# Second attention by head and 256 queries, with the last dense layer inside its block

## The chip, the cores and the metric

The kernel runs on all 8 cores of one Trainium2 chip, each with its own half of the tokens of one of four sequences; the cores don't talk to each other. The metric is the device time of the slowest core in microseconds. Three runs of the kernel before gave 798.05, 801.15 and 802.83 us, median 801.15.

## The reference, cut to what matters

The reference is two transformer layers in a row on `x` of shape (4, 1024, 256). The first attention is sparse and isn't touched. What follows it is

```
x = x + attn_b(layernorm(x))            # 16 heads over 4 key heads, 16 wide
x = x + ffn(layernorm(x))               # ternary weights, relu squared, 640 hidden

q, k, v = (x*cw) @ Wq, x @ Wk, x @ Wv
qk = q @ k.T * scale + slope[head] * -|i - j|
qk = where(|i - j| <= 32 or i < 64 or j < 64, -1e9, qk)
out = softmax(qk) @ v @ Wo + bo
```

Each core computes 512 queries against all 1024 keys (its own 512 first, the other half behind them).

## The kernel before

**Operands.** The queries and keys of the second attention are split into three bf16 parts, which stand in rows of one 128-row operand together with rows for the distance term and two rows for the negated row maximum. So one bf16 product of `Q` and `Kb` (or `Ka`, for keys behind the query) gives the finished scores; small products with an identity add the band that is left out (`Dk`, `Dq`) and its corners (32 columns each). `project_b` computes queries and keys, writes them to DRAM (`qbd`, `kbd`) and SyncE (SP) loads them back in the operand's layout (`b_queries`, `b_keys`, `b_operands`, lines 2264 to 2293). `b_tables` loads the band tables and the distance rows.

**A unit** is one of four key heads, with the four query heads that share it and all 512 queries. `B_MAX` (line 2195) lists 32 banks of 512 scores, queries on partitions, of which VectorE takes the maximum. `split_max` joins the halves and splits the maximum in two bf16 parts; TensorE turns them (`turn_max`), ScalarE copies them (`take_max`), and SP writes them by two DMAs into the operand's two rows (`max_rows`, line 2335). Only then can the unit's 32 score banks (`B_BANKS`: 8 key tiles by 4 heads, keys on partitions, 512 queries each) be computed: ScalarE takes the exponential of each, and TensorE multiplies it with the values (`values`, line 2415: four heads by 512 columns for one key tile).

**Order.** `b_stream` writes it out: all 32 maxima of unit 0 stand ahead of the first score, the maxima of unit u+1 are spread over unit u's scores, one per score, and end 7 scores (`B_AHEAD`) ahead of the next unit, the turned maximum 5 ahead. Every engine walks this list. Scores go through two PSUM banks in turn (3 and 4), maxima and outputs through a ring of three, output sums through banks 5 and 6. Score k waits for exponential k-2; the values of a key tile are issued two scores behind its last score.

**Loads.** At the end of `project_b` SP issues unit 0's own keys and queries, writes the other half's keys and waits for that. In `attention_b` SP loads unit 0's other keys, then units 1 and 2, then waits for unit 0's maxima; unit 3's tables and operands follow when unit 0's values are done.

**The last dense layer** is a block of its own behind the attention (`dense_stage` with the tag `attb`, line 1730 on, two pairs of 128-row tiles): it turns the attention output (L1788), projects it (L1796), adds it and the bias (L1902, L1906), normalises (L1910 to L1927, the root by ScalarE's Sqrt and a Newton step), turns the rows (L1807), computes 640 hidden columns (L1817), relu (L1874), square (L1936), second product (L1828), add (L1941) and writes out (L1775). The sparse attention has the same layer for its own tiles inside its block (`PairDense`), where the root is computed on GpSimd by a power and eight small steps (L1668 to L1681).

Of the kernel before, what the change touches and what calls it, by code (L numbers as in the profile page):

```python
# [22 lines left out]
BF16 = mybir.dt.bfloat16  # L23
# [4 lines left out]
N, D = 1024, 256  # L28
# [1936 lines left out]
def project_b(nc, sems, G, I, S):  # L1965


    with ExitStack() as ctx:
# [36 lines left out]
        with nc.Block() as block:  # L2005
            @block.sync
            def _(sp):
# [5 lines left out]
                for f in range(2):  # L2013
                    sp.wait_ge(dve.sem, dve.at(0, f"l{f}"))
                    sp.dma_start(S["qbd"][:, f * P:f * P + P, :].rearrange("s p t -> p s t"),
                                 split[:, f]).then_inc(s_wq[f], 16)
# [5 lines left out]
                sp.wait_ge(s_wq[0], 16)  # L2022
                b_queries(sp, S, G["B"], 0)
                write_keys(1)
                sp.wait_ge(s_wk[1], 16)
                sp.wait_ge(s_wq[1], 16)
# [166 lines left out]
B_BANKS = [(kt, g) for kt in range(QT) for g in range(GB)]  # L2193
B_MAX = [(qt, g, kh) for kh in range(2) for qt in range(OT) for g in range(GB)]
NSB = len(B_BANKS)
NMAX = len(B_MAX)
B_OUT = ("rcp", "mul")
NBUF_B = 3

B_AHEAD = 7  # L2200


def b_stream():

    plan = [(-1, "max", 0, j) for j in range(NMAX)] + [(-1, "turn max", 0, 0)]
    for u in range(1, UB):
        lo, hi = NSB * (u - 1) - B_AHEAD, NSB * u - B_AHEAD
        plan += [(max(-1, lo + j * (hi - lo) // NMAX), "max", u, j) for j in range(NMAX)]  # L2210
        plan.append((hi + 2, "turn max", u, 0))
    plan += [(NSB * (u + 1) + 3, "O", u, 0) for u in range(UB)]
    return sorted(plan, key=lambda e: e[0])


B_PLAN = b_stream()
B_RING = [e[1:] for e in B_PLAN if e[1] != "turn max"]


def b_buffers(m, sems):  # L2220
# [3 lines left out]
        "Q": [m.sb(f"B_Q{p}", [P, GB, HALF], BF16) for p in R],  # L2224
# [3 lines left out]
        "Dk": [m.sb(f"B_Dk{p}", [P, 2, 3, GB, P], BF16) for p in R],  # L2228
        "Dq": [m.sb(f"B_Dq{p}", [P, 2, GB, P], BF16) for p in R],
# [6 lines left out]
B_CONSTANTS, B_TABLES, B_LOADS = 2 + 3 * NBUF_B, 4, 9  # L2236


def b_constants(sp, I, BB):

    bf = lambda name: I[name].bitcast(BF16)
    for name, src in (("identb", "identb"), ("corners", "b_corners")):
        sp.dma_start(BB[name][:], bf(src)).then_inc(BB["s_c"], 16)
    for p in range(NBUF_B):

        sp.dma_start(BB["Q"][p][RB_ROWS:P], bf("zero_rows")[0:P - RB_ROWS].rearrange("r (g t) -> r g t", g=GB)).then_inc(BB["s_c"], 16)
        sp.dma_start(BB["Kb"][p][RB_MAX:P], bf("b_kb_rows")).then_inc(BB["s_c"], 16)
        sp.dma_start(BB["Ka"][p][RB_MAX:P], bf("b_ka_rows")).then_inc(BB["s_c"], 16)


def b_tables(sp, I, BB, u):
# [3 lines left out]
    sp.dma_start(BB["Q"][p][RB_MAX:RB_ROWS].rearrange("r g t -> r (g t)"),  # L2255
                 bf("b_q_rows")[un].rearrange("u r g t -> (u r) (g t)")).then_inc(BB["s_tab"][p], 16)
    sp.dma_start(BB["Dq"][p][:].rearrange("p z g k -> p (z g k)"),
                 bf("b_dq")[un].rearrange("u p z g k -> (u p) (z g k)")).then_inc(BB["s_tab"][p], 16)
    for half in range(2):
        lo = 64 * half  # L2260
        sp.dma_start(BB["Dk"][p][lo:lo + 64].rearrange("p z s g q -> p (z s g q)"),
                     bf("b_dk")[un, lo:lo + 64].rearrange("u p z s g q -> (u p) (z s g q)")).then_inc(BB["s_tab"][p], 16)


def b_queries(sp, S, BB, u):

    p, un = u % NBUF_B, bass.ds(u, 1)
    qd = S["qbd"].rearrange("s (h d g) t -> s h d (g t)", h=HB, g=GB)
    row = 0
    for n in (3, 2, 1):  # L2270
        sp.dma_start(BB["Q"][p][row:row + DB * n].rearrange("r g t -> r (g t)"),
# [15 lines left out]
def b_operands(sp, S, BB, u):  # L2287

    b_queries(sp, S, BB, u)
# [4 lines left out]
def attention_b(nc, sems, G, I, S):  # L2294


    with ExitStack() as ctx:
        m = Mem(nc, ctx)
        BB = G["B"]
        Q, Kb, Ka, V, Dk, Dq, identb, corners = (BB[x] for x in ("Q", "Kb", "Ka", "V", "Dk", "Dq", "identb", "corners"))  # L2300
# [3 lines left out]
        mx = m.sb("B_max", [P, 2, GB, OT])  # L2304
        mj = m.sb("B_max_joined", [P, GB * OT])
        mxs = m.sb("B_maxsplit", [P, 2, GB * OT], BF16)
        mT = m.sb("B_maxT", [GB * OT, 2, P], BF16)
        osb = m.sb("B_out_cols", [P, 2, GRP])
        och = m.sb("B_out_rows", [P, 2, OT * GB, DB + 1])
        orc = m.sb("B_weights", [P, 2, OT * GB])  # L2310
        psum = m.ps("B_psum")
        ident, VBr, att = G["ident"], G["VB"], G["ATTB"]
        turned = psum[:, 7, :].bitcast(BF16)
        c0, c1 = corners[:, 0], corners[:, 1]

# [3 lines left out]
        s_st = sems("b_scores_ready")  # L2319
        s_p = sems("b_probs_ready")  # L2320
        s_pv = sems("b_probs_used")
        s_r = sems("b_ring_filled")
        s_rf = sems("b_ring_read")
        s_x = sems("b_turned_ready")
        s_xf = sems("b_turned_read")
        s_oc = sems("b_out_cols_ready")
        s_m = sems("b_max_rows_loaded")
        chain = Steps(sems("b_max_steps"), ["join", "hi", "lo"])
        outs = Steps(sems("b_output_steps"), list(B_OUT))
        RING = 3  # L2330
        ring_at = {e: n + 1 for n, e in enumerate(B_RING)}

        with nc.Block() as block:
            @block.sync
            def _(sp):
                def max_rows(u, p):

                    sp.wait_ge(s_xf, u + 1)
                    for s in range(2):
                        sp.dma_start(Q[p][RB_MAX + s:RB_MAX + s + 1].rearrange("r g (t q) -> r (g t) q", q=P),  # L2340
                                     mT[:, s, :]).then_inc(s_m, 16)


                b_keys(sp, S, BB, 0, "Kb", HALF, N, BB["s_other"])
                for u in range(1, NBUF_B):
                    b_operands(sp, S, BB, u)
                max_rows(0, 0)
                for u in range(UB):
                    if u + 1 < UB:
                        max_rows(u + 1, (u + 1) % NBUF_B)  # L2350
                    if u + NBUF_B < UB:

                        sp.wait_ge(s_pv, NSB * (u + 1))
                        b_tables(sp, I, BB, u + NBUF_B)
                        b_operands(sp, S, BB, u + NBUF_B)

            @block.tensor
            def _(te):
                def add(out, stationary, moving, start=False):
                    return nc.tensor.matmul(out, stationary, moving, start=start, stop=True, skip_group_check=True)  # L2360

                def max_scores(p, j, out):

                    qt, g, kh = B_MAX[j]
                    q = Q[p][:, g, P * qt:P * qt + P]
                    if kh == 0:
                        c = P * qt
                        last = add(out[:, 0:c + P], q, Kb[p][:, 0:c + P], True)
                        if c + P < HALF:
                            last = add(out[:, c + P:HALF], q, Ka[p][:, c + P:HALF])  # L2370
                        last = add(out[:, c:c + P], identb[:], Dq[p][:, min(qt, 1), g, :])
                        if qt:
                            last = add(out[:, c - 32:c], identb[:], c1)
                        if qt < OT - 1:
                            last = add(out[:, c + P:c + P + 32], identb[:], c0)
                    else:
                        last = add(out, q, Kb[p][:, HALF:N], True)
                        if qt == 0:
# [400 lines left out]
```

## Time and profile before

| what | us |
|---|---|
| profiled execution, its own time | 797.79 |
| its span (slowest core, 4) | 796.3 |
| last stage of projection to first products of the second attention | 605 to 613 |
| 32 maxima of unit 0, then wait for the first score | 613 to 638.9 |
| scores and values of four units | 638.9 to 754.6 |
| last outputs and end of block | 754.6 to 758 |
| last dense layer and output | 758 to 796.3 |

Times within the span count from its start. The profile names engines as PE (TensorE matmuls), PEld (its weight loads), DVE (VectorE), ACT (ScalarE), POOL (GpSimd) and SPq (SP's issue of DMAs). A product's duration includes some 160 ns in which the next product already runs, so the pace is read from start to start. An fp32 product stands as two instructions.

### The profile page before, as it was taken

The numbers are of one execution on the slowest core, as the hardware profiler recorded it, in microseconds if no ns is written. First come the engines' busy times: TensorE is split into PE (matmuls) and PEld (weight loads), VectorE is DVE, ScalarE is ACT, GpSimd is POOL, SyncE is SP. The second block draws the span as 40 slices with busy tenths as digits, with TensorE's granted clock in tenths as the row PEclk, the third lists the DMA queues.
The fourth block names the chain that finished last, engine by engine and source line by source line (L and its number), as shares of the span: only waits on it lengthen the run. The fifth ranks groups of instructions, "written<-read, shape, count | busy, mean of one in ns | idle before, by whom it ended". The sixth has DMA issues, their size and how long they took to land. (4 is left out here: it accounts for less than half of the span.)

```text
span 796.3 us, 19463 instructions; the slowest of 8 cores (791.0 to 796.3 us)
## 1 busy us (share of the span) xinstructions
PE 648.3 (81%) x6434; PEld 354.4 (45%) x6452; DVE 468.3 (59%) x944; ACT 377.9 (47%) x718; POOL 153.8 (19%) x407
## 2 busy tenths in 40 slices
PE   2981769988899889999899998885573799998667
PEld 2430445544556445564444443442532355453246
DVE  3473776687776987759787760101453977772042
ACT  1232023633654557546467777763241056666611
POOL 1045012324343223322122222422000000000000
PEclk9885555766999999999899999998876699999969
DMA  7767529231323224203022000003602202000000
GB/s 176 141 143 133 84 54 241 46 62 31 65 32 59 48 35 64 36 1 49 2 36 37 2 2 3 2 2 69 129 11 85 69 2 67 27 2 1 1 0 27
DMA packets 43625, 41.36 MB, mean 52 GB/s; under 512 B 11378, under 2 KB 38780, under 8 KB 42890
## 3 DMA queue, kind: packets, MB, share of 16 engines
q1 hardware_dynamic: 43466, 40.09, 24.9%
q8 instruction: 56, 0.92, 0.5%
q14 instruction: 39, 0.32, 0.2%
q0 software_dynamic: 64, 0.04, 0.1%
HBM read 29.19 MB, written 5.77 MB: 44 GB/s over the span
## 5 line engine op out<-in xcount | busy, mean ns | idle before, releaser
L1225 ACT ACTIVATE A_probs<-A_psum 128x512 f32<-128x512 f32 x384 | 216.1, 598 | 141.8 <-PE A_psum L1009 138.1
L1313 DVE TENSOR_REDUCE A_max<-A_psum 128x1 f32<-128x768 f32 (+6 forms) x172 | 175.7, 1044 | 49.6 <-PE A_psum L1009 48.9
L1009 PE MATMUL A_psum<-A_Q,A_K 114*128 114x512 bf16 x288 | 102.3, 397 | 9.4 <-ACT A_probs L1225 5.8
L1009 PE MATMUL A_psum<-A_K,A_Q 112*128 112x512 bf16 (+8 forms) x384 | 98.9, 353 | 10.6 <-DVE A_max L1313 7.9
L2512 DVE TENSOR_REDUCE B_max<-B_psum 128x1 f32<-128x512 f32 x128 | 80.8, 685 | 22.6 <-PE B_psum L2360 19.0
L2494 ACT ACTIVATE B_probs<-B_psum 128x512 f32<-128x512 f32 x128 | 71.9, 596 | 43.7 <-PE B_psum L2360 43.1
L1009 PE MATMUL A_psum<-A_probs,Vf 128*32 128x256 f32 (+1 forms) x1280 | 83.2, 380 | 3.7 <-POOL A_probs L1471 1.6
L1471 POOL TENSOR_SCALAR_AFFINE_SELECT A_probs<-A_probs 128x256 f32<-128x256 f32 (+1 forms) x96 | 49.0, 514 | 168.7 <-ACT A_probs L1225 165.3
L1009 PEld LDWEIGHTS A_psum<-A_probs,Vf 128*32 128x32 f32 x1280 | 35.8, 113 | 42.4 <-issue 30.0
L2360 PE MATMUL B_psum<-B_Kb,B_Q 128*128 128x512 bf16 (+3 forms) x118 | 43.2, 366 | 12.2 <-PEq L2005 10.2
L1009 PEld LDWEIGHTS A_psum<-A_K,A_Q 96*128 96x128 bf16 (+3 forms) x384 | 31.2, 103 | 49.3 <-issue 37.6
L1300 DVE TENSOR_REDUCE A_max<-A_psum 128x8 f32<-128x1024 f32 x32 | 38.8, 1220 | 15.9 <-PE A_psum L1009 15.6
L1009 PE MATMUL A_psum<-A_causal_q,A_identb 128*128 128x128 bf16 (+2 forms) x216 | 46.4, 251 | 0.0
L2360 PE MATMUL B_psum<-B_Q,B_Kb 128*128 128x512 bf16 (+3 forms) x120 | 39.6, 335 | 5.5 <-ACT B_probs L2494 4.5
L1009 PEld LDWEIGHTS A_psum<-A_Q,A_K 114*128 114x128 bf16 x288 | 25.3, 99 | 38.0 <-issue 28.7
L2360 PE MATMUL B_psum<-B_corners,B_identb 128*128 128x32 bf16 x256 | 36.9, 182 | 1.4 <-ACT B_probs L2494 1.0
L2417 PE MATMUL B_psum<-B_probs,B_V 128*32 128x512 f32 x256 | 34.1, 604 | 3.4 <-ACT B_probs L2494 3.4
L1398 DVE RECIPROCAL A_weights<-A_out_rows 128x24 f32<-128x24 f32 x32 | 9.5, 296 | 46.0 <-ACT A_out_rows L1245 46.0
L1009 PE MATMUL A_psum<-A_Kc,A_Qc 64*128 64x16 bf16 (+3 forms) x512 | 18.1, 184 | 22.5 <-PEq L306 17.4
L1485 POOL TENSOR_TENSOR A_weights<-A_weights,GT 128x24 f32<-128x24 f32 x32 | 8.2, 255 | 137.3 <-DVE A_weights L1398 137.3
L1009 PEld LDWEIGHTS A_psum<-A_causal_q,A_identb 128*128 128x128 bf16 x216 | 20.9, 102 | 27.1 <-issue 7.7
L2360 PEld LDWEIGHTS B_psum<-B_Kb,B_Q 128*128 128x128 bf16 x128 | 12.7, 99 | 37.8 <-issue 35.4
(294 smaller groups left out, 1010.7 us busy)
## 6 DMA issues: line engine op xcount, KB each, us to landing
qd<-p_split SPq DMA_DIRECT2D x8, 384.0 KB, 7.9
A_Q<-qd SPq DMA_DIRECT2D x16, 192.0 KB
B_Dk<-in_b_dk SPq DMA_DIRECT2D x8, 384.0 KB
A_Q<-qd SPq DMA_DIRECT2D x16, 128.0 KB
A_Qc<-qd SPq DMA_DIRECT2D x8, 192.0 KB
A_KW<-A_K SPq DMA_DIRECT2D x12, 120.0 KB, 4.7
X<-in_x SPq DMA_DIRECT2D x4, 256.0 KB, 4.5
rope_q<-in_rope_q SPq DMA_DIRECT2D x1, 1024.0 KB, 14.3
```

Of the source, the lines that this page charges most:

```text
L1009: return nc.tensor.matmul(out, stationary, moving, start=start, stop=True, skip_group_check=True)
L1225: nc.scalar.activation(probs[:, e % NP, :], src, ACT.Exp, scale=SCALE_A).then_inc(s_ar, 1)
L1300: op = nc.vector.reduce_max(mx[:, 0, i].rearrange("p g t -> p t g"), src.rearrange("p (t g k) -> p t g k", t=2, g=GA), AX)
L1313: op = nc.vector.reduce_max(dst, src, AX)
L1398: nc.vector.reciprocal(orc[:, n % 2], och[:, n % 2, :, :, DA]).then_inc(s_rcp, 1)
L1471: nc.gpsimd.affine_select(part, part, pattern=[[0, g], [1, P]], base=0, channel_multiplier=-1, compare_op=ALU.is_ge, fill=0.0).then_inc(s_ ...
L1485: nc.gpsimd.tensor_tensor(orc[:, z], orc[:, z], gate, ALU.mult).then_inc(outs.sem, 1)
L2360: return nc.tensor.matmul(out, stationary, moving, start=start, stop=True, skip_group_check=True)
L2417: last = nc.tensor.matmul(psum[32 * g:32 * g + 32, 5 + u % 2, :], V[p][:, kt, :], probs[:, (GB * kt + g) % NP, :], start=(kt == 0), stop=True,
L2494: nc.scalar.activation(probs[:, k % NP, :], psum[:, 3 + k % 2, :], ACT.Exp, scale=SCALE_B).then_inc(s_p, 1)
L2512: nc.vector.reduce_max(mx[:, kh, g, qt:qt + 1], src, AX).then_inc(s_rf, 1)
```

## The change

A unit is cut in two steps of 256 queries each: eight steps (`B_STEPS`), 16 maxima (`B_MAX`, by key half c, query tile t and head) and 16 score banks (8 key tiles by 2 pairs of heads, 256 queries each) per step. Band and corner tables are joined (`Dj`, 192 wide) so that one product adds both; the two lower bf16 parts for the even heads stand in `Dl`. `qbd` is laid out by query half, written by four DMAs instead of two and read in 6 per head instead of 3.

One list, `make_b_plan`, orders all engines' work. Scores and turned maxima go through a ring of four PSUM banks, output sums through one bank, maxima and outputs through a ring of three. The values of two key tiles follow three scores behind (`B_LAG`). The maxima of step n+1 end 7 scores ahead of it, the turned maximum 4.5 ahead. All of unit 0's other keys are loaded in `project_b`, and the first product waits for all 15 loads. SP issues unit 1's operands first, unit 2's behind the second max rows, unit 3's tables and operands behind the fourth.

The last dense layer's separate block is gone. `TileDense` does it per 128-row tile within the same list (`LAST`), in two pairs: tiles 0 and 1 (queries done at the seventh step) start 9 scores before the end, with the root on GpSimd; tiles 2 and 3 follow the last outputs, with the root by ScalarE, whose table is loaded ahead. The bias is added to the residual rows by GpSimd at the block's start.

```diff
-B_BANKS = [(kt, g) for kt in range(QT) for g in range(GB)]
-B_MAX = [(qt, g, kh) for kh in range(2) for qt in range(OT) for g in range(GB)]
+QH = 2 * P
+B_STEPS = [(u, qh) for u in range(UB) for qh in range(2)]
+B_BANKS = [(kt, gp) for kt in range(QT) for gp in range(2)]
+B_MAX = [(c, t, g) for c in range(2) for t in range(2) for g in range(GB)]
+B_AHEAD, B_LAG = 7, 3
+LAST = [(-9, "datt", 0), (-8.9, "datt", 1), (-6, "dproj", 0), (-5.9, "dproj", 1), (-5.8, "dstat", 0), (-5.7, "droot", 0),
+        (-5.6, "dnorm", 0), (0.5, "drows", 0), (0.6, "drows", 1), (2.4, "dhid0", 0),
+        (3.6, "dhid1", 0), (3.7, "dhid2", 0), (3.8, "dsq0", 0), (3.81, "dsq1", 0), (3.82, "dsq2", 0),
+        (4, "datt", 2), (4.1, "datt", 3), (4.2, "dhid0", 1), (4.3, "dhid1", 1), (4.4, "dsq0", 1), (5, "dproj", 2),
+        (5.1, "dproj", 3), (5.2, "dhid2", 1), (5.3, "dstat", 1), (5.31, "dsq1", 1), (5.32, "droot", 1), (5.33, "dnorm", 1),
+        (5.34, "dsq2", 1), (5.4, "dlayer", 0), (7, "drows", 2), (7.1, "drows", 3), (7.3, "dlayer", 1)]
+LAST += [(8 + t + 0.1 * c, F_TAGS[c], t) for t in (2, 3) for c in range(6)] + [(12, "dlayer", 2), (13, "dlayer", 3)]
+def make_b_plan():
+    plan = [(-40 + j, "max", 0, j) for j in range(NMAX)] + [(-2, "turn max", 0, 0)]
+    for n in range(NSTEP):
+        lo = NSB * n
+        plan += [(lo + k, "score", n, k) for k in range(NSB)]
+        plan += [(lo + 4 * i + 3 + B_LAG + 0.2, "values", n, i) for i in range(4)]
+        plan.append((lo + NSB - 1 + B_LAG + 0.3, "cols", n, 0))
+        plan.append((lo + NSB - 1 + B_LAG + (2.4 if n < NSTEP - 1 else 1), "O", n, 0))
+        plan.append((lo + NSB - 1 + B_LAG + (3.4 if n < NSTEP - 1 else 1.5), "weigh", n, 0))
+        if n:
+            first = lo - NSB - B_AHEAD
+            plan += [(max(0, first) + j * (lo - B_AHEAD - max(0, first)) / NMAX + 0.5, "max", n, j) for j in range(NMAX)]
+            plan.append((lo - B_AHEAD + 2.5, "turn max", n, 0))
+    plan += [(NBANK + at, tag, x, 0) for at, tag, x in LAST]
+    plan.append((NBANK + 2.45, "root table", 0, 0))
...
-                sp.wait_ge(s_wq[0], 16)
-                b_queries(sp, S, G["B"], 0)
                 write_keys(1)
+                sp.wait_ge(s_wq[0], 32)
+                for qh in range(2):
+                    b_queries(sp, S, G["B"], 0, qh)
                 sp.wait_ge(s_wk[1], 16)
-                sp.wait_ge(s_wq[1], 16)
+                b_keys(sp, S, G["B"], 0, "Kb", HALF, N, G["B"]["s_ld"][0])
+                sp.wait_ge(s_wq[1], 32)
...
-                b_keys(sp, S, BB, 0, "Kb", HALF, N, BB["s_other"])
-                for u in range(1, NBUF_B):
-                    b_operands(sp, S, BB, u)
-                max_rows(0, 0)
...
+                b_operands(sp, S, BB, 1)
+                for n in range(NSTEP):
+                    max_rows(n)
+                    if n == 1:
+                        b_operands(sp, S, BB, 2)
+                    if n == 3:
+                        sp.wait_ge(s_pv, NSB * 2)
+                        b_tables(sp, I, BB, 3)
+                        b_operands(sp, S, BB, 3)
...
+                    if j == 0 and qh == 0:
+                        te.wait_ge(s_ld[p], 16 * (B_LOADS * (u // NBUF_B + 1) + (3 if p == 0 else 0)))
...
-            attention_b(nc, m.sem, G, I, S)
-        dense_stage(nc, m.sem, G, I, S, G["XR"], G["ATTB"], OT, PER, "attb", "w_o", "b_o", out)
+            attention_b(nc, m.sem, G, I, S, out)
```

## Rows read from the trace of the kernel before

**Rows 1.** Busy time by stage: us, PE, PEld, DVE, ACT, POOL, clock, DMA share, GB/s.
```profile
612.70:634.00 21.30, 16.88 (x91) 7.70 (x92) 20.69 (x41) 0.00 (x0) 0.77 (x3) 0.66 0.27 65
...
662.90:692.90 30.00, 28.27 (x266) 14.38 (x270) 21.71 (x39) 18.61 (x35) 0.30 (x1) 1.00 0.22 62
...
729.40:754.80 25.40, 19.52 (x166) 8.02 (x166) 1.12 (x3) 16.76 (x33) 0.00 (x0) 1.00 0.01 2
...
758.00:796.30 38.30, 28.43 (x112) 23.08 (x112) 13.08 (x36) 7.09 (x13) 0.00 (x0) 0.82 0.04 14
```
**Rows 2.** Timeline, first maxima to first score: start, us, engine, line, idle before.
```profile
613.01 0.27 PE L2360 MATMUL B_psum<-B_Kb,B_Q 128*128 128x128 bf16 x1 [10.25 <-PEq L2005]
...
613.92 19.23 DVE L2512 TENSOR_REDUCE B_max<-B_psum 128x1 f32<-128x512 f32 x32
...
634.59 1.28 ACT L2478 ACT_TABLE_LOAD   x1 [30.85 <-PE B_psum L2426]
...
638.89 0.10 PEld L2360 LDWEIGHTS B_psum<-B_Q,B_Kb 128*128 128x128 bf16 x1 [0.25 <-issue]
```
**Rows 3.** Timeline of SP's issues at the seam of the two blocks.
```profile
605.11 0.66 SPq L2010 DMA_DIRECT2D kbd<-pb_ksplit  x1
612.71 1.83 SPq L2282 DMA_DIRECT2D B_Kb<-kbd  x3
```
**Rows 4.** Timeline of TensorE within a unit, with its pace from start to start.
```profile
646.17 0.38 PE L2360 MATMUL B_psum<-B_Kb,B_Q 128*128 128x512 bf16 x1
646.38 0.22 PE L2360 MATMUL B_psum<-B_Dq,B_identb 128*128 128x128 bf16 x1
646.44 0.18 PE L2360 MATMUL B_psum<-B_corners,B_identb 128*128 128x32 bf16 x1
646.47 0.27 PE L2360 MATMUL B_psum<-B_Q,B_Ka 128*128 128x256 bf16 x1
...
646.87 1.06 PE L2417 MATMUL B_psum<-B_probs,B_V 128*32 128x512 f32 x8
647.87 0.39 PE L2360 MATMUL B_psum<-B_Kb,B_Q 128*128 128x512 bf16 x1
```
**Rows 5.** Timeline in the last unit, and its last value products.
```profile
746.88 0.86 PE L2360 MATMUL B_psum<-B_Q,B_Kb 128*128 128x512 bf16 x2 [0.68 <-ACT B_probs L2494]
...
753.55 1.06 PE L2417 MATMUL B_psum<-B_probs,B_V 128*32 128x512 f32 x8 [1.14 <-ACT B_probs L2494]
```
**Rows 6.** Timeline of a turned maximum, its DMAs, and the next unit's first score.
```profile
662.91 0.28 PE L2426 MATMUL B_psum<-B_identb,B_maxsplit 128*16 128x128 bf16 x2
...
664.89 1.14 SPq L2340 DMA_DIRECT2D B_Q<-B_maxT  x2
...
668.48 0.39 PE L2360 MATMUL B_psum<-B_Q,B_Kb 128*128 128x512 bf16 x1
```
**Rows 7.** Landing of the max rows' DMAs, all eight (line L2340).
```profile
DMA to landing us min/median/max: 1.6/1.7/1.9
```
**Rows 8.** Timeline of the first load for unit 3.
```profile
668.65 0.32 SPq L2255 DMA_DIRECT2D B_Q<-in_b_q_rows  x1
```
**Rows 9.** Busy time in a stretch behind these loads (columns as in rows 1).
```profile
676.00:684.00 8.00, 7.70 (x77) 4.04 (x76) 5.77 (x10) 4.96 (x10) 0.00 (x0) 1.00 0.19 64
```
**Rows 10.** Timeline of the last dense layer.
```profile
764.57 0.69 DVE L1902 TENSOR_TENSOR X_rolled<-attb_psum,X_rolled 128x512 f32<-128x512 f32 x1 [6.99 <-PE attb_psum L1796]
...
770.10 1.09 PE L1807 MATMUL attb_psum<-ident_f,attb_xn 128*128 128x128 f32 x4 [3.34 <-DVE attb_xn L1927]
...
784.15 8.80 PE L1828 MATMUL attb_psum<-wproj,attb_hidden 128*128 128x256 f32 x40
```
**Rows 11.** Timelines: a 128-row tile's hidden products; a root on GpSimd, first and last.
```profile
499.02 0.70 POOL L1668 TENSOR_TENSOR pd_rstd<-pd_var,pd_power 128x2 f32<-128x2 f32 x1 [0.76 <-DVE pd_var L1657]
...
502.28 0.20 POOL L1681 TENSOR_TENSOR pd_rstd<-pd_rstd,pd_scratch 128x2 f32<-128x2 f32 x1
...
562.35 2.47 PE L1817 MATMUL att_psum<-att_xnT,wfc 128*128 128x128 f32 x20 [0.71 <-ACT att_xnT L1867]
```

More of the change, by code:

```diff
@@ L2220, in b_buffers @@
+B_PLAN = make_b_plan()
+B_ACT_RING = ("score", "turn max", "datt", "drows", "dhid0", "dhid1", "dhid2")
+B_DVE_RING = ("max", "O", "dproj", "dlayer")
+BA_ITEMS = [e[1:] for e in B_PLAN if e[1] in B_ACT_RING]
+BD_ITEMS = [e[1:] for e in B_PLAN if e[1] in B_DVE_RING]
 def b_buffers(m, sems):
@@ L2410, in values @@
-                def values(u, p, kt):
-                    te.wait_ge(s_p, NSB * u + GB * kt + GB)
-                    if kt == 0:
-                        wait(te, s_oc, u - 1)
-                    for g in range(GB):
-                        last = nc.tensor.matmul(psum[32 * g:32 * g + 32, 5 + u % 2, :], V[p][:, kt, :],
-                                                probs[:, (GB * kt + g) % NP, :], start=(kt == 0), stop=True,
-                                                skip_group_check=True)
-                    last.then_inc(s_pv, GB)
@@ new lines, in values @@
+                def values(n, i):
+                    u, qh = B_STEPS[n]
+                    te.wait_ge(s_ar, a_at["score", n, 4 * i + 3])
+                    if i == 0:
+                        te.wait_ge(s_v, u + 1)
+                        wait(te, s_oc, n)
+                    for kt in (2 * i, 2 * i + 1):
+                        for g in range(GB):
+                            pr = probs[:, (NSB * n + 2 * kt + g // 2) % NP, QH * (g % 2):QH * (g % 2) + QH]
+                            last = nc.tensor.matmul(psum[32 * g:32 * g + 32, ACC, 0:QH], V[u % NBUF_B][:, kt, :], pr,
+                                                    start=(kt == 0), stop=True, skip_group_check=True)
+                    last.then_inc(s_pv, 4)
@@ L2543, in _ @@
-                due = []
-                for n, (tag, u, i) in enumerate(B_RING):
-                    while tag == "O" and due:
-                        output(*due.pop(0))
-                    ve.wait_ge(s_r, n + 1)
-                    src = psum[:, n % RING, :]
-                    if tag == "O":
-                        take(u, src)
-                        due += [(u, step, n + 1) for step in B_OUT]
-                        continue
-                    if i == 0 and u:
-                        ve.wait_ge(chain.sem, chain.at(u - 1, "lo"))
-                    maximum(i, src)
-                    if due:
-                        output(*due.pop(0))
-                    if i == NMAX - 1:
-                        split_max(u, n + 1)
```

552 lines of the change are left out of this document (357 added, 195 removed).

## The prediction

> **What bounds the kernel now.** I read the busy time by stage first, then the timeline at each seam between stages, then SP's own timeline, and last the busy time of short stretches for the DMA. The change touches the last 190 us only, which fall into four stages [rows 1]. From 612.7 to 638.9 nothing of the softmax runs: VectorE reduces 32 banks back to back in 19.23 us, 0.60 us each, until 633.2, and then the maximum takes its way through PE, ACT and SP to the first score at 638.9 [rows 2]. In a unit of 30.0 us the PE is busy for 28.3, VectorE for 21.7, ScalarE for 18.6 [rows 1], so the PE is the bound, but not at its peak: its durations overlap, and the work itself is less (below). In the last unit neither PE (19.5 of 25.4) nor ScalarE (16.8) is full: they wait for each other over two banks, 0.68 us at a time [rows 1, 5]. The last dense layer is a chain with idle ends: 41.7 us from the last value products' end at 754.6 [rows 5] to the end of the span.
>
> **Start of the block.** Before, the first product ran at 613.0, held by the write of the other keys, which was issued at 605.1 behind the query loads; SP came out of its wait for it at 612.7 [rows 2, 3]. Now that write goes ahead of the query loads (issue at about 604.6), the six query loads take SP 6 x 0.6 = 3.7 us to 609, and three key loads of 1.83 us stand at the end [rows 3]: the block can start at 611. But the first product now waits for these three as well, and they queue behind the queries. The queries' bytes, with that write, needed until shortly before 612.7 before; issued some 2 us later they should be there by 613.5, and the keys about 1.5 behind them, an estimate. I take 615.0 for the first product, 2 later than before; bounds 0 (the loads spread better) and +4 (each queues in full behind the other). Its price for unhidden loads is the whole shift, as nothing else is ready. The tables' fifth DMA is issued in the dense stage ahead, where SP waits anyway: nothing.
>
> **To the first score.** 16 maxima instead of 32: -9.6 us [rows 2]. The rest of the way (split 1.0 and turning up to 634.6, table load 1.28, copy, two DMAs; 638.9 - 633.2 = 5.7 us) stays. First score: 638.9 + 2 - 9.6 = 631.3. Not all of this is gain: the maxima of step 1, and those that were done in that wait, now stand among the scores.
>
> **Work of the PE from the first score.** Pace from start to start: 512 columns 0.215 us, 128 columns 0.055, 32 columns 0.03, one group of values 1.00 [rows 4]. The columns are the same before and after. A step's scores: 16 x 0.213 and, in four banks on the diagonal, 320 columns of joined table and 256 of lower parts (0.24 each), and 0.1 of corners: 4.5. Its maxima: 16 x 0.213, 8 x 160 columns (0.53), 0.25 of corners: 4.2. Values: four groups, 4.0 (two half groups with weights of their own could cost 0.1 more each; nothing taken). Turning the maximum 0.2 [rows 6], 0.28 with its latency, two output transposes 0.27 (an estimate from the four of the dense layer, 1.09 at half clock [rows 10]). So eight steps cost 36 + 32 + 3.3, and seven sets of maxima 29.4: 100.7. Dense work ahead of the last values (two tiles turned, projected, turned): 0.5 + 1.8 + 0.5 = 2.8. Sum 103.5.
>
> **Stalls of the PE.** By the same pace a unit's work before is 26.9 (scores 9.6, maxima 8.6, values 8.0, rest 0.7) against 30.0 measured [rows 1]: 3.1 lost, and 27 against 17.5 in the last. Four banks and a lag of three let PE run ahead of ScalarE, which the two banks forbade. But VectorE has 16 x 0.61 + 1.0 for the split + 1.0 for the output (an estimate: three small operations with their waits, as the split's) = 11.8 us of a step of 13.2, over three banks as before, so some of it stays. Bounds for a step are 0 and 1.6 (as before); I take 0.8 for each of six steps: 4.8. The first step holds 22 maxima (16 in nine scores): VectorE needs 14.5, the PE 14.2, so 1 us, and the PE comes out of an idle 4.9 us. The clock then matters: after the idle stretch ahead of 613 it was granted in half (mean 0.66 over the first 21 us, [rows 1]); 1 us more for it. Last step: ScalarE has 23 exponentials of some 0.53 (16.76 / 33 is 0.51, [rows 1]) and four copies, 14, the PE about 15, no loss there.
>
> **Handing over the maximum.** Before: turned at 662.91, copied behind two exponentials, two issues from 664.89, the second 0.57 later and 1.7 to its landing: 667.2, for a score at 668.48 [rows 6, 7]. After: four scores, five maxima and one value group cover it, 1.0 + 1.5 + 1.0 = 3.5 us, against 0.9 + 0.6 + 1.7 = 3.3 at best and 4.3 as before. It is seven handovers, not three. Bounds for one are -0.2 (hidden) and +0.8; the 0.8 of a step above holds it. One is worse: the fifth max rows are issued some 14 us after the fourth's, behind unit 3's tables and operands. The same loads, begun at 668.65, still ran at 684, 15 us and more, and from 676 on at a share of only 0.19, that is about three engines of sixteen [rows 8, 9]. With 17 us and the issues before them they would now land some 20 us after the turned maximum, and the score needs its row at 17.5: 2 us; bounds 0 and 5. The Trainium skill, "DMA: Bandwidth & Descriptors", section "Queues, rings and completion order", says that each DMA engine takes its descriptors in the order of its ring, whichever DMA they belong to. By it the small DMA waits for the large one on the few engines that both use; the trace agrees as far as the share of 0.19 tells, but shows no such pair at once. If it were not so, the 2 us would be 0.
>
> **The last values.** For tiles 0 and 1, from the end of projection: add and statistics 2.2, root on GpSimd 502.48 - 499.02 = 3.5 [rows 11], normalise 0.9: 6.6 us, with five scores and two value groups, 3.3 us, to cover it. PE then stands in front of the transposes, and the last values stand behind those; ScalarE is still at its last exponentials for 1.5 of it. Cost 2, bounds 0 and 3.5. So the last values end at 631.3 + 103.5 + 4.8 + 2 + 2 + 2 = 745.6 (before: 754.6).
>
> **The tail.** PE work from there: hidden of tiles 0 and 1 at 2.3 each (2.47 with latency, [rows 11]) 4.6, output 0.3, tiles 2 and 3 turned 0.5, projected 1.8, four second products at 8.8 / 4 = 2.2 [rows 10] 8.8, rows turned 0.5, hidden 4.6: 21.1. It has one gap: from the projection of tiles 2 and 3 to their normalised rows it took 770.1 - 764.6 = 5.5 before [rows 10], now without the bias' 0.8 about 4.9, under a third hidden part (0.5) and a second product (2.2): 2.2. Sqrt's table load (1.28) is hidden beneath the hidden products of tile 0; without that cover it would cost its 1.28. End: last add and DMA, 796.3 - 792.95 = 3.3 [rows 10]. Sum 26.6; I take 27, against 41.7. A block seam, a table load, the bias and most waits are gone. If the clock falls in the gap as it did (0.82 in this stage, [rows 1]), 3 more.
>
> **Sum.** 745.6 + 27 = 772.6 for the span, against 796.3: -23.7. With the 1.5 between span and own time (797.79) it is 774.1; the median of the runs stands 3.4 above that execution: 777.5, and I say 777. For the likeliest case alone 768 to 787.
>
> **Rivals.**
> - *The stalls stay.* If VectorE over three banks, not the two score banks, made the PE wait, steps cost 15 us as half a unit does now, and the last unit's pace stays at 0.84 per bank: +0.8 x 6 and +4 to +5, 787. For it: VectorE's 11.8 of 13.2. Against: each of the last unit's waits is on ScalarE, with no maxima at all [rows 5].
> - *All overlaps.* Loads in time, no stall, no handover seen: -2 -4.8 -2 -2: 766. Against it: seven handovers with cover equal to their length.
> - *Slower: the handover decides.* If the PE gets no cover, since it has run up to four banks ahead and has nothing of its list left to do, each costs its whole 4.3 to 5.7 us [rows 2, 6]. Seven at 5 us are +35, less what is in the sum: 808. It is slower from 3.9 us lost at each of seven (24 us of gain and the 4 that a measurement can tell). For it: the cover is shorter than before (3.5 against 5.6). Against it: maxima of the following step already stand in that stretch.
> - *Slower by the clock.* The PE would lose the full clock in its many short waits over four banks. At half clock a step of 13.2 becomes 26; two steps lost are +26: 803. Against it: 1.00 in the second unit and in the last with gaps of 0.68 us twice in every four banks [rows 1, 5]. The Trainium skill, "TensorE: Matmul & The Clock Gate", section "A second HAM failure mode: psum-queue depth-cycling", says that short idles between groups that cycle PSUM banks make the clock go up and down. This trace disagrees, with 1.00 in a stage of just that kind.
>
> **Numbers.** Forecast 0.60; stalls stay 0.19; all overlaps 0.10; handover 0.05; clock 0.02; the remaining 0.04 is a change that gives back its gain in small mishaps, within 0.5% (4 us, what a measurement can tell from no change). So faster 0.89, same 0.04, slower 0.07. Range 764 to 791.
>
> **What would show it.** First product near 615 and first score near 631; a run of 16 maxima of about 9.6 us; steps of about 14 us with a PE busy over 0.93; ScalarE's waits on the PE in the last step gone; one wait for max rows at the fifth step; the last value products near 746, a gap of about 2 us ahead of the turned rows of tile 2, span 773. Wrong would be: steps of 15 us or more (stalls), a PE gap ahead of every step's first score (handover), a clock under 0.9 between them, or a first product behind 619.

## The result, and the profile after

The changed kernel took 785.69 us in the median (782.86 to 789.2), the kernel before 799.89 beside it. The ratio is 0.983, 95% interval 0.981 to 0.986: 1.7% faster, where 3% was forecast. The time lies in the range of 764 to 791. (In some executions one die is slower than the other, at a lower clock; the times and ratios given here leave these out.) The span of the profiled core was 785.3 us, against 796.3.

That core, core 6, is the slowest for a reason outside the change: it came to the first write of keys for the second attention at 596.65, the other seven between 588.1 and 593.5. So the stages are compared below as medians over the eight cores, each read from the timelines (columns in us; "last keys" is the issue of the other half's key write, a step goes from its first exponential to the next step's, the last one to the end of the last value products):

| | before | forecast | after |
|---|---|---|---|
| last keys' write to first product | 8.0 | 10.4 | 11.0 |
| first product to first exponential | 26.6 | 17.0 | 17.3 |
| first exponential to last value products | 114.9 | 114.3 | 121.6 |
| from there to the end | 41.6 | 27 | 26.1 |
| span, median of the cores | 793.5 | 772.6 (one core) | 778.8 |

Three of the four lines came out within a microsecond of the forecast; the third is 7.3 us too long, and holds the miss (the forecast's 114.3 counts from the first score, which stands some 0.7 ahead of the first exponential, so that the miss is nearer 8). By steps it is, after: 16.8, 14.1, 14.0, 17.1, 14.5, 14.1, 13.9, 17.5. The forecast's own terms, laid on the same marks, give 15.7, 13.9, 13.9, 15.9 (its end waits for the fifth max rows), 13.9, 13.9, 12.3 and 14.7. (Its sum had 13.1 of work in every step before the last. By these marks the first step holds three value groups and the last five, 1.0 each; and the first holds 22 maxima, the seventh ten, 0.26 each.) The excess is in four places: +1.1 in the first step, +1.2 in the fourth with +0.6 in the fifth, +1.6 in the seventh, +2.8 in the last.

The busy time of stretches in the changed kernel, core 6: first maxima, steps 1, 3, 4 and 8, and the tail (columns as in [rows 1]):

```profile
620.50:631.00 10.50, 8.25 (x48) 4.17 (x48) 9.63 (x16) 0.00 (x0) 0.30 (x2) 0.71 0.17 55
637.80:654.60 16.80, 16.50 (x146) 8.28 (x144) 14.31 (x26) 9.55 (x17) 0.00 (x0) 0.93 0.01 2
668.70:682.70 14.00, 14.00 (x150) 7.92 (x146) 10.58 (x21) 9.59 (x19) 0.29 (x1) 1.00 0.03 7
682.70:700.20 17.50, 14.43 (x146) 7.75 (x144) 11.96 (x24) 9.45 (x20) 0.00 (x0) 0.94 0.41 101
743.00:759.30 16.30, 13.15 (x132) 7.06 (x129) 3.56 (x12) 9.94 (x21) 2.25 (x9) 1.00 0.00 1
759.30:785.30 26.00, 21.38 (x138) 18.92 (x138) 10.14 (x33) 7.26 (x20) 0.00 (x0) 1.00 0.06 21
```

A plain step (the third) has the PE busy throughout, at full clock, and VectorE for 10.58 of 14.00: the waits over two banks of [rows 5] are gone. The fourth step has much the same PE work, 14.4, and 3.1 us of idle time; the DMA share of 0.41 says what else is going on. The tail has 21.4 of PE work in 26.0, against 28.4 in 38.3 in [rows 1]. Part of that is the clock, 1.00 where it was 0.82: 0.18 of 38.3 is some 7 us, an estimate, of the 15.5 that the tail gained.

The timelines of the changed kernel, core 6: SP's issues at the start of the block, the first product, VectorE's first maxima, the first score, and VectorE in step 1:

```profile
609.08 0.66 SPq L2010 DMA_DIRECT2D kbd<-pb_ksplit  x1
609.84 3.69 SPq L2293 DMA_DIRECT2D B_Q<-qbd  x6
613.62 2.14 SPq L2304 DMA_DIRECT2D B_Kb<-kbd  x3
...
620.54 0.26 PE L2502 MATMUL B_psum<-B_Kb,B_Q 128*128 128x128 bf16 x1 [13.31 <-DMA B_Kb<-kbd]
621.37 9.65 DVE L2689 TENSOR_REDUCE B_max<-B_psum 128x1 f32<-128x512 f32 x16 [3.99 <-PE B_psum L2502]
636.64 0.58 PE L2502 MATMUL B_psum<-B_Q,B_Kb 128*128 128x512 bf16 x1 [4.38 <-DMA B_Q<-B_maxT]
638.34 0.69 DVE L2689 TENSOR_REDUCE B_max<-B_psum 128x1 f32<-128x512 f32 x1 [6.49 <-PE B_psum L2502]
639.63 6.18 DVE L2689 TENSOR_REDUCE B_max<-B_psum 128x1 f32<-128x512 f32 x10 [0.60 <-PE B_psum L2502]
646.12 3.08 DVE L2689 TENSOR_REDUCE B_max<-B_psum 128x1 f32<-128x512 f32 x5 [0.31 <-PE B_psum L2502]
```

The write of the last keys now stands ahead of the query loads (before: behind them, [rows 3]), and three key loads end the queue; the first product waits for those, 11.5 us behind the write on this core. The first maxima take 9.65 for 16 instead of 19.23 for 32 [rows 2]. Then VectorE is idle for 6.49 while the maximum travels, and has 22 maxima to do behind it.

### The profile page after: what moved, and what is told of

Its sections match the earlier page's. It is cut to its first block and busy times, and to the rows that moved or that the text cites. A ratio compares the mean times of both kernels' runs of the same rounds, so it can differ in the third digit from the quotient of the medians.

```text
span 785.3 us, 19965 instructions; the slowest of 8 cores (774.0 to 785.3 us)
## 1 busy us (share of the span) xinstructions
PE 641.9 (82%) x6580; PEld 357.4 (46%) x6580; DVE 469.8 (60%) x971; ACT 380.9 (49%) x736; POOL 158.0 (20%) x418
## 5 line engine op out<-in xcount | busy, mean ns | idle before, releaser
L2502 PE MATMUL B_psum<-B_Kb,B_Q 128*128 128x512 bf16 (+2 forms) x160 | 48.1, 325 | 13.6 <-DMA B_Kb<-kbd 13.3
L1300 DVE TENSOR_REDUCE A_max<-A_psum 128x8 f32<-128x1024 f32 x32 | 38.7, 1219 | 16.8 <-PE A_psum L1009 16.5
L2502 PE MATMUL B_psum<-B_Q,B_Kb 128*128 128x512 bf16 (+1 forms) x112 | 40.0, 371 | 9.4 <-DMA B_Q<-B_maxT 9.2
L2577 PE MATMUL B_psum<-B_probs,B_V 128*32 128x256 f32 x512 | 34.3, 385 | 0.2 <-ACT B_probs L2642 0.2
L1009 PE MATMUL A_psum<-A_KW,A_Q 112*64 112x128 bf16 x512 | 24.8, 250 | 6.3 <-DMA A_KW<-A_K 5.8
L2502 PEld LDWEIGHTS B_psum<-B_Kb,B_Q 128*128 128x128 bf16 x160 | 15.9, 101 | 29.6 <-issue 26.9
```

What stands on the lines that cost most here:

```text
L1300: op = nc.vector.reduce_max(mx[:, 0, i].rearrange("p g t -> p t g"), src.rearrange("p (t g k) -> p t g k", t=2, g=GA), AX)
L2577: last = nc.tensor.matmul(psum[32 * g:32 * g + 32, ACC, 0:QH], V[u % NBUF_B][:, kt, :], pr, start=(kt == 0), stop=True, skip_group_check=True)
```

## Experiments

Each is the changed kernel with one edit, and its ratio is to the kernel before, which was run on the same chip beside it. The changed kernel itself stands at 0.9834, with 0.0026 either way; a single edit worth 2 us (0.0025) can't be told from it by the time. So the verdict on an edit rests on the stage that it touches, on all eight cores, where the pace of the plain steps repeats to 0.1 us. Step lengths are medians over the cores.

**The attention alone, the old dense stage behind it.** `LAST` is empty, the dense stage of the kernel before follows the block.

> The attention part of the change alone: the last dense layer runs in its own block behind it, as before the change. Theory (the gain is the tail's): first score to last values falls from the 120.8 to 124 us per core of the changed kernel by the 2.8 us of dense products and the 2.5 us wait for normalised rows, to about 116 to 118, against 115 before; the tail from the last values is again 41.7 us against 26. So it costs some 10 us of the change's 14 and runs at about 796, a ratio of 0.995 to before. Rival (the attention itself carries half of the gain, and the dense work inside costs what it saves): 790 or less, ratio 0.985.

Measured: 792.36 us, ratio 0.9941 (0.9921 to 0.9962). First exponential to last values took 116.6, from there to the end 40.5. So of the 1.66% gained, 0.6% (4.7 us) is the attention's and 1.1% (8.6 us) the interleaved dense work's. The first step is 17.1 here too: its excess has nothing to do with the dense work. The last step is 11.4, and with the dense work 17.5, that is 6.1 more, where 4.8 was forecast (2.8 of products, 2 of waiting). The split is not quite clean: the third step is 15.7 here where it was 14.0, for a late landing of the fourth max rows that comes back below, and the third to the fifth together are 0.4 longer than in the changed kernel.

**Rows of tiles 0 and 1 behind the last values.**

```diff
-(0.5, "drows", 0), (0.6, "drows", 1)
+(2.35, "drows", 0), (2.36, "drows", 1)
```

> The turning of tile 0's and 1's normalised rows stands behind the last value products instead of ahead of them. Theory: TensorE waited 2.7 us for these rows while the last exponentials had long ended; the last values move forward by about 2.5 us, and the rows are ready by then or soon after, so the end moves by 1.5 to 2.5 us. Rival: the last outputs aren't what the end hangs on, TensorE has 21 us of dense products to do anyway and the time moves by less than 0.7 us, as the wait for the rows only comes later.

Measured: 785.31 us, ratio 0.9859 (0.983 to 0.9889), not distinguishable from the changed kernel by time. The last step fell from 17.5 to 13.8, the tail rose from 26.1 to 28.0: 1.8 us less in sum, and the median span 776.5 against 778.8. The PE's timeline in the changed kernel, core 0, and then in this one, core 0:

```profile
745.01 1.08 PE L2334 MATMUL B_psum<-ident_f,e_xn 128*128 128x128 f32 x4 [2.71 <-DVE e_xn L2413]
746.02 1.94 PE L2577 MATMUL B_psum<-B_probs,B_V 128*32 128x256 f32 x16
```
```profile
747.89 1.07 PE L2577 MATMUL B_psum<-B_probs,B_V 128*32 128x256 f32 x16 [0.89 <-ACT B_probs L2642]
749.71 0.73 PE L2334 MATMUL B_psum<-ident_f,e_xn 128*128 128x128 f32 x4 [0.75 <-DVE e_xn L2413]
750.84 1.13 PE L2347 MATMUL B_psum<-e_xnT,wfc 128*128 128x128 f32 x8 [0.40 <-ACT e_xnT L2663]
```

In the changed kernel the PE waits 2.71 for the normalised rows, and then turns them and does the last values at half clock: 1.08 and 1.94 instead of 0.73 and 1.07. With the rows behind, the wait falls into three parts of 0.89, 0.75 and 0.40, and the clock stays. So the wait was forecast well (2) and its consequence, 1.2 us of half clock on five of the eight cores, was not. What the edit gains is mostly the clock; the wait itself is 2.0 in sum, 0.7 less than it was. By core it shows plainly: last step and tail together took 42.3 on the three cores that kept their clock and 43.7 or more on the five others, and 41.8 with the edit.

**Unit 3's tables a step sooner.**

```diff
-                    if n == 3:
+                    if n == 2:
                         sp.wait_ge(s_pv, NSB * 2)
                         b_tables(sp, I, BB, 3)
+                    if n == 3:
                         b_operands(sp, S, BB, 3)
```

> Unit 3's tables are issued one step sooner, behind the third max rows; its operands stay behind the fourth. Theory: the fourth step took 16.6 us and not 14.0, since the fifth max rows queue behind 17 DMAs on shared DMA engines; with the five large tables gone from that queue it takes 14.0 to 14.5, and the clock doesn't fall there on any core: 2.5 us, on cores whose clock fell 4. Rival (the operands alone are what blocks, as they use few DMA engines for 10 us): still 15.5 or more. Second rival: the tables now delay the fourth max rows and the third step gets what the fourth loses.

Measured: 782.01 us, ratio 0.9801 (0.9782 to 0.982). The fourth step is 14.2 on each of the eight cores, where it was 16.6 to 17.5, and the fifth 14.0 instead of 14.5; no other step changed by more than 0.6. That is 3.3 us in the two: the 2 that the forecast had priced and most of the 1.8 that came on top. SP's issues around the fifth max rows in the changed kernel, core 6, with the first score that they release:

```profile
681.99 1.05 SPq L2283 DMA_DIRECT2D B_Dl<-in_b_dl  x1
683.08 0.60 SPq L2281 DMA_DIRECT2D B_Dj<-in_b_dj  x1
...
684.36 3.82 SPq L2293 DMA_DIRECT2D B_Q<-qbd  x6
688.22 1.82 SPq L2304 DMA_DIRECT2D B_Ka<-kbd  x3
690.09 1.82 SPq L2304 DMA_DIRECT2D B_Kb<-kbd  x3
693.50 1.40 SPq L2471 DMA_DIRECT2D B_Q<-B_maxT  x2
...
698.94 0.59 PE L2502 MATMUL B_psum<-B_Q,B_Kb 128*128 128x512 bf16 x1 [3.06 <-DMA B_Q<-B_maxT]
```

and in this kernel, core 0: the tables are issued at 661 to 664, the operands behind the fourth max rows, and in the stretches of the third to the fifth step the PE is idle for 0.2 to 0.5 us each:

```profile
663.24 0.60 SPq L2283 DMA_DIRECT2D B_Dl<-in_b_dl  x1
669.43 1.40 SPq L2471 DMA_DIRECT2D B_Q<-B_maxT  x2
670.87 3.75 SPq L2293 DMA_DIRECT2D B_Q<-qbd  x6
674.66 1.82 SPq L2304 DMA_DIRECT2D B_Ka<-kbd  x3
676.53 1.83 SPq L2304 DMA_DIRECT2D B_Kb<-kbd  x3
683.40 1.38 SPq L2471 DMA_DIRECT2D B_Q<-B_maxT  x2
```
```profile
658.60:672.60 14.00, 13.80 (x147) 7.88 (x146) 10.57 (x21) 9.59 (x18) 0.29 (x1) 1.00 0.37 82
672.60:686.80 14.20, 13.74 (x145) 7.64 (x147) 11.96 (x24) 9.44 (x19) 0.00 (x0) 1.00 0.20 51
686.80:700.80 14.00, 13.80 (x148) 7.99 (x149) 10.86 (x22) 9.62 (x18) 0.00 (x0) 1.00 0.01 2
```

In the changed kernel the max rows are issued from 693.50, 1.6 us after the end of the last operand load's issue, and the score that needs them starts 4.0 us after the end of their own. A lone pair landed in 1.7 [rows 7]. The only edit here is when the tables are issued, so the pair waited for loads ahead of it. Whether it is the tables' bytes or the 3 us by which their issue held up the operands' isn't separated. The Trainium skill, "DMA: Bandwidth & Descriptors", section "Queues, rings and completion order", says that each DMA engine works through its ring in order; the small DMA behind the large ones is a case of it, and the trace agrees: with the tables begun a step sooner the score waits for nothing.

**Seven maxima of step 1 in the first wait.** They stand ahead of the first score in the list instead of among the scores.

```diff
+            if n == 1:
+                plan += [(-1.9 + 0.1 * j if j < 7 else (j - 7) + 0.5, "max", n, j) for j in range(NMAX)]
+            else:
...
```

> Seven of step 1's maxima are put between the turned maximum of step 0 and the first score, where TensorE and VectorE were idle for 4.4 and 6.5 us. Theory: the first step falls from 16.7 to 17.8 us (by core) to 13 to 14, as it held 22 maxima, bound by VectorE, and began at half clock; the first score comes at the same time or up to 0.5 us later. Gain 3 us. Rival (the first step is long for its loads or for the clock, not for its maxima): it stays above 16.

Measured: 779.13 us, ratio 0.9781 (0.976 to 0.9801). The first step is 13.5, as expected, and the first exponential comes no later (17.3 behind the first product). But first exponential to last values is 120.4, only 1.2 shorter than in the changed kernel: the third step is now 15.9, the fourth 16.3, the fifth 15.5. The rows of VectorE in the wait, and of the PE where two gaps appeared (core 0):

```profile
620.68 4.28 DVE L2692 TENSOR_REDUCE B_max<-B_psum 128x1 f32<-128x512 f32 x7 [0.93 <-PE B_psum L2505]
...
668.39 0.38 PE L2505 MATMUL B_psum<-B_Q,B_Kb 128*128 128x512 bf16 x1 [1.58 <-DMA B_Q<-B_maxT]
...
684.11 0.38 PE L2505 MATMUL B_psum<-B_Q,B_Kb 128*128 128x512 bf16 x1 [2.12 <-DMA B_Q<-B_maxT]
```

Of the 3.3 us gained in step 1, 1.9 are given back in the third step, which ends with a wait for the fourth max rows, and 0.3 in the fourth and fifth together. The fifth max rows stand behind unit 3's loads, as before. The fourth don't: they are issued at 664.10, ahead of the tables, with the DMA engines idle in the 4 us before:

```profile
664.10 1.30 SPq L2474 DMA_DIRECT2D B_Q<-B_maxT  x2
665.50 0.41 SPq L2280 DMA_DIRECT2D B_Q<-in_b_q_rows  x1
```
```profile
660.00:664.00 4.00, 3.85 (x43) 2.27 (x42) 3.51 (x9) 2.91 (x6) 0.00 (x0) 1.00 0.00 0
664.00:668.00 4.00, 2.82 (x29) 1.20 (x27) 3.03 (x5) 2.24 (x5) 0.00 (x0) 1.00 0.07 19
```

The wait ahead of the score that needs them is 1.4 to 2.5 on the eight cores. In the changed kernel the same pair, with the tables issued as closely behind it, makes no score wait; in the joint run below, where the tables go ahead of it, neither. So it isn't the queue of loads ahead, and its cause stays open.

**First loads in another order.** Queries of half 0, the other keys, then the queries of half 1 on a semaphore of their own, for which only step 1's maxima wait.

```diff
-                for qh in range(2):
-                    b_queries(sp, S, G["B"], 0, qh)
+                b_queries(sp, S, G["B"], 0, 0)
                 sp.wait_ge(s_wk[1], 16)
                 b_keys(sp, S, G["B"], 0, "Kb", HALF, N, G["B"]["s_ld"][0])
+                b_queries(sp, S, G["B"], 0, 1, G["B"]["s_other"])
...
-                        te.wait_ge(s_ld[p], 16 * (B_LOADS * (u // NBUF_B + 1) + (3 if p == 0 else 0)))
+                        te.wait_ge(s_ld[p], 16 * B_LOADS * (u // NBUF_B + 1))
...
+                    if n == 1 and j == 0:
+                        te.wait_ge(BB["s_other"], 16 * 3)
```

> Unit 0's other keys are loaded ahead of the queries of its second half, and the first product waits for 12 loads instead of 15. Theory: the first product came 11 us after the issue of the last keys' write, against 8 before, since it waited for all queries; now it comes 8 to 9 us after it, and the whole block moves by 2 to 3 us. Rival (the loads share DMA engines, so that what is issued matters and not the order, or the block's start itself is late): less than 1 us.

Measured: 782.39 us, ratio 0.981 (0.9791 to 0.9828). The first product comes 8.3 us behind the write of the last keys, against 11.0 in the changed kernel and 8.0 in the one before. So what was paid at the start was the three query loads in the queue ahead of the keys, and they can be moved. Of the 2.7 gained, 2.0 are given back until the last values (steps 1 and 5 of 17.5 and 15.6). That is the clock: it was granted to 0.88 and 0.90 in these two steps in the median of the cores, against 0.94 and 0.98 in the changed kernel. Why more cores fell to half clock here wasn't settled.

**A ring of two banks for the scores.** `RING_A` is 2 instead of 4.

> Scores, turned maxima and dense banks go through two PSUM banks instead of four, all else as changed. Theory: the four banks made half units of 14.0 us out of 15.0; with two a step in the middle is 15.0 or more again and the last step, without maxima, loses 3: 10 us in all, 795. Rival (VectorE and its ring of three limit the steps, or cutting in halves alone made them faster): steps stay at 14.0 to 14.3.

Measured: 791.21 us, ratio 0.9919 (0.9903 to 0.9935). Plain steps are 15.1 to 15.2, the last 18.8, first exponential to last values 127.9. The waits of the PE in the whole stretch, core 0:

```profile
PE B_psum L2502 <- ACT B_probs L2642: 5.7, 16, 0.7
PE B_psum L2502 <- DMA B_Q<-B_maxT: 5.7, 2, 4.4
```

Waits for ScalarE, 0.7 at most, are back, as in [rows 5]. The four banks are worth 1.1 us a step and 6.3 until the last values, and 3.1 more in the tail, 29.3, whose dense products use the same banks. The last step loses 1.3 and not the 3 expected. Half a unit before was 15.0, which two banks alone bring back, so that pace came from them.

**Maxima over half the columns.** Each reduction reads 256 of its 512 columns; the results are maxima of a part only.

> VectorE reduces only 256 of each bank's 512 scores, so that a maximum takes about 0.4 us instead of 0.6; the result is not the reference's maximum. Theory (TensorE bounds the steps in the middle, VectorE the start): the first sixteen maxima take 9.6 us less 2 or more, to TensorE's pace at the low clock, and the first step falls by 1 to 2 us; steps in the middle stay at 14.0, at most 0.3 less. Rival (VectorE bounds them over its three banks): 13.2, the plain work of TensorE.

Measured in one execution, 782.5 us: the second step is 14.1 and the third 13.9, as in the changed kernel, though VectorE is busy for only 7.85 and 7.73 of 14.0. The first product to the first exponential took 14.5 instead of 17.3, the first step 16.0 instead of 16.8:

```profile
614.16 7.27 DVE L2689 TENSOR_REDUCE B_max<-B_psum 128x1 f32<-128x256 f32 x16 [3.95 <-PE B_psum L2502]
...
644.80:658.80 14.00, 13.79 (x146) 7.58 (x145) 7.85 (x22) 9.30 (x19) 0.00 (x0) 1.00 0.19 50
658.80:672.80 14.00, 14.00 (x149) 7.95 (x148) 7.73 (x22) 9.59 (x19) 0.30 (x1) 1.00 0.05 10
```

So VectorE sets nothing in a plain step, and the stall of 0.8 per step that the forecast put down to it isn't one. In the first step it does. Core 6, at the clock of 0.93 that it had in the changed kernel too, takes 15.6 with the PE never idle, where it took 16.8:

```profile
627.00:642.60 15.60, 15.60 (x145) 8.37 (x144) 9.51 (x26) 9.28 (x17) 0.00 (x0) 0.93 0.01 2
```

So VectorE's price there is 1.2, and what is left is the PE's own work, 14.5 at full clock (15.6 times 0.93).

**Last maximum handed over three scores sooner.** The last step's maxima end 10 scores ahead of it instead of 7. It is aimed at a wait of 1.5 us at the start of the last step (core 0 of the changed kernel):

```profile
729.90 0.81 PE L2502 MATMUL B_psum<-B_Q,B_Kb 128*128 128x512 bf16 x3 [1.51 <-DMA B_Q<-B_maxT]
```

> The changed kernel, with the maxima of the last step and its turned maximum three scores sooner (10 instead of 7 ahead of its first score); nothing else. Theory: the last handover is the only one without following maxima to cover it, and costs the wait of 1.5 us at the start of the last step; three scores more of cover remove it: the step before the last is then 14.0 to 14.5 (its work only moves), the wait for the last max rows is below 0.3, and the first score to last values shorten by 1.2 to 1.6 us, or 0.2% of the time. Rival: PE has no other work to put there, since the list holds the same work in all, and what was the wait turns up as a wait for ScalarE in the last step (bank pace, as in the kernel before): gain below 0.5 us.

Measured: 784.0 us, ratio 0.9844 (0.9813 to 0.9875), no difference. The wait is gone, but steps 6 and 7 together are 27.9 instead of 28.0. The timeline, core 0, shows what took its place:

```profile
733.15 0.27 PE L2586 MATMUL B_psum<-B_identb,B_maxsplit 128*8 128x128 bf16 x2 [0.61 <-DVE B_maxsplit L2703]
...
736.17 1.07 PE L2578 MATMUL B_psum<-B_probs,B_V 128*32 128x256 f32 x16 [0.22 <-ACT B_probs L2643]
```

The maxima packed closer make the PE wait for VectorE (0.61), and without maxima to fill in it waits for ScalarE, 0.22 at a time. The rival was right in its main point: the wait changed its name. Its gain of at most 0.5 holds, and the theory's 1.2 doesn't.

**Four edits at once:** rows late, tables sooner, loads reordered, filled wait; then **a fifth**, the last handover.

> The four edits of order together: rows late, tables sooner, loads reordered, wait filled. Theory: they act in different places and add up, 2 + 2.6 + 2.5 + 3: 10 us less than the changed kernel's 785.7 and a ratio of 0.971 to the kernel before. Rival (what one saves the next wait takes): 0.978 or more.

> The changed kernel with five edits at once: rows of tiles 0 and 1 behind the last values, unit 3's tables a step sooner, first loads reordered, seven maxima of step 1 in the first wait, and the last maximum handed over three scores sooner. With the first four alone first score to last values took 111.3 us (median of the cores) and the ratio was 0.9692. Theory: the fifth takes another 1.2 to 1.6 us: 110 us, ratio 0.967 to 0.968. Rival: no change against the four, 0.969 to 0.970.

Measured with four: 773.0 us, ratio 0.9692 (0.9673 to 0.971). Steps: 12.8, 14.1, 14.1, 14.2, 14.0, 14.1, 14.1, 13.8; first exponential to last values 111.3, tail 28.0, median span 766.5. From the changed kernel, the edits took by themselves 1.8 us (rows), 3.2 (tables), 0.7 (loads) and 1.2 (filled wait), each counted over all stages that it touched, 6.9 in sum; together they took 11.3 (2.8 at the first product, 0.2 to the first exponential, 10.3 behind it, less 1.9 in the tail). What was given back in the single runs is kept here: no late max rows, and a clock of 1.00 in the fifth step on every core. With five: 769.2 us, ratio 0.9653 (0.9632 to 0.9674); the two intervals touch. Its traces show only 0.3 less in the stretch (111.0), so it isn't shown that the fifth edit does anything; each beats both kernels. The PE's waits in that stretch with four edits, core 0:

```profile
PE B_psum L2505 <- DMA B_Q<-B_maxT: 2.6, 4, 1.5
PE B_psum L2582 <- ACT B_probs L2647: 1.1, 2, 0.9
PE B_psum L2337 <- DVE e_xn L2416: 0.8, 1, 0.8
```

## Why the prediction was right, and where it was not

- *Start of the block.* Forecast 10.4 us from the last keys' write to the first product, measured 11.0: the mechanism was right (three key loads queued behind the query loads), and the run with the other order shows it. The size was 0.6 low, inside its bounds.
- *To the first score.* -9.6 forecast, -9.3 measured. Right.
- *The PE's work in a step.* Forecast 13.1 of work and 0.8 of stall, 13.9; measured 13.9 to 14.1. The sum was right by luck, as its division was wrong: 0.8 too much for a stall and 0.9 too little for work. There is no stall by VectorE: halving its work left the step at 14.0. The same shortfall stood in [rows 1]: the unit of 30.0 had the PE busy for 28.27, so at most 1.7 of the 3.1 called lost was waiting. The missing 0.9 stands in no wait that a row names. Summed from start to start over the third step (core 0), the score and maximum products take 7.5 us where 6.8 was counted, and the table, lower-part and corner products among them 2.25 where 1.84 was. What makes these distances longer than in [rows 4] wasn't settled.
- *The first step.* Forecast 15.7: 13.7 of work, 1 for VectorE and 1 for the clock; measured 16.8. The two prices came out: the clock took about 1.2 (0.93 over 16.8), and VectorE 1.2 by the run with half its work. VectorE isn't busy throughout, 14.31 of 16.80: its first maximum at 638.34 stands alone, 0.60 of idle time behind it, and the PE's value groups leave it idle for 0.31 and 0.54 more. The excess of 1.1 is mostly the PE's own work, 14.5 for 13.7, the same shortfall as in the plain steps, here with no stall term to cover it. Moving seven maxima ahead, into 6.5 idle us, took 3.3 off the step.
- *The fifth max rows.* 2 us forecast, 2.6 to 3.2 measured on the eight cores, and on four of them the clock fell behind it. The mechanism was right, shown by moving the tables; the term was 1.8 low with what followed.
- *The last handover.* The forecast covered each handover by four scores, five maxima and a value group, 3.5 us. The last step's maximum has no maxima behind it, so its cover is 1.5 short of that, and the PE stands for 1.51. The experiment shows that it isn't bought off by an earlier place in the list, as the work ahead of it is then short of VectorE and ScalarE.
- *The last step.* The step that failed is "no loss there" beyond the 2 us of waiting, with nothing taken for the clock behind that wait. The wait is 2.7; the rows and values behind it ran at half clock on five cores (1.2 more); and the PE waits 0.45 for ScalarE, which had been starved for 2.06 us by a projection and a value group of 3.0 back to back. That is 2.35 of the 2.8; the rest isn't settled.
- *The tail.* 27 forecast, 26.1 measured, on one core 28.6, where the clock was 0.74 around its one gap (1.8 measured, 2.2 forecast). Right.
- *Rivals.* The stalls stay: no, steps are 14.0; its time of 787 lies near the result, but for reasons that it doesn't name. All overlaps: no, though the edits show that most of it can be had. The handover decides: no, of the seven behind the first one waited 2.59 (the queue), one 1.51 (the last), one 0.2 and four nothing that a row shows (core 0). The clock between the banks: the Trainium skill, "TensorE: Matmul & The Clock Gate", section "A second HAM failure mode: psum-queue depth-cycling", would have it go up and down in a stretch of this kind. The granted clock is 1.00 in the third step of the changed kernel on all cores, and with two banks, where the PE waits 16 times for up to 0.7, it is 1.00 from the second to the seventh step on all cores, so the traces disagree. Where it fell in the changed kernel from the second step on, it was behind a single wait: of 2.7 to 3.1 us on some cores, and once, in the tail of core 4, of 1.8.

Most of the forecast's mechanisms held; the stall by VectorE in plain steps and the last step without loss didn't, and the gain is little more than half of what was forecast. What the miss comes to: +1.1 for the first step, +1.8 for the fifth max rows, +1.6 for the last handover, +2.8 for the last step, +0.9 at the start, -0.9 in the tail. The largest is the last step's.

## What to carry to other kernels

Where two engines have nearly the same work in a step (here 14.3 and 14.5 us), expect it to take longer than either (1.2 us here, before the clock), and look for idle time ahead of the step in which some of the work can be done. A single wait of TensorE should be priced with the half clock that may stand behind it: here it followed some waits of 1.8 to 3.1 us, and cost 1.2 us at the normalised rows and 0.8 to 1.6 in the fifth step, on the cores that had it. And a gain in one place can be lost in the next, to late rows or to the clock: four edits gave 6.9 us one by one and 11.3 together.

## What had not been expected of the hardware

The same wait of 2.7 us for the normalised rows was followed by half clock on cores 0, 1, 2, 4 and 5 of the changed kernel and by full clock on 3, 6 and 7. At the fifth max rows it was the cores 1, 3, 6 and 7 that fell, behind waits of 3.08, 2.97, 3.06 and 2.75, while core 4 kept full clock behind 3.18 and core 5 behind 2.88. So the length of the wait doesn't decide it. Core 6 there, in stretches of 4 us, was at 1.00 up to the wait:

```profile
692.00:696.00 4.00, 3.88 (x35) 1.64 (x33) 3.54 (x6) 2.54 (x6) 0.00 (x0) 1.00 0.22 70
696.00:700.00 4.00, 1.06 (x5) 0.65 (x6) 0.82 (x2) 0.40 (x1) 0.00 (x0) 0.77 0.06 20
700.00:704.00 4.00, 4.00 (x42) 2.48 (x40) 1.58 (x3) 2.16 (x4) 0.00 (x0) 0.80 0.00 0
704.00:708.00 4.00, 4.00 (x42) 2.23 (x40) 3.43 (x8) 2.48 (x5) 0.00 (x0) 1.00 0.02 4
```

What a wait of this length costs thus differs from core to core, 1.2 us at the normalised rows or nothing, and since the slowest core sets the time, it should be counted in full. What decides it was not tried.
